# Moving the steps at which gathered rows are let go and summed in a product-key attention layer

**Trace summary.** One profiled execution on the slowest core, in us unless ns is written; L12 is line 12 of the kernel. 1 busy time (PEld: TensorE's weight loads), 2 busy tenths in 40 slices (PEclk: granted clock), 3 DMA queues, 4 the chain that ended last, 5 costly groups with the idle time before them and its releaser, 6 DMA issues.

```text
span 5354.8 us, 95954 instructions
## 1 busy us (share of the span) xinstructions
PE 4184.7 (78%) x24372; PEld 2594.6 (48%) x24372; DVE 4268.5 (80%) x16637; ACT 2267.5 (42%) x5431; POOL 3186.0 (59%) x3410
## 2 busy tenths in 40 slices
PE   5666666517888888888888888888888888888897
PEld 4444443204455555555555555555555555555565
DVE  4566666598898979897989797979797989797932
ACT  3333333203444444444444444444444444444454
POOL 0011110036777777777777777777777777777773
PEclk8655555758999999999999999999999999999999
DMA  1000000202333232323232323232323232323231
GB/s 47 1 0 0 0 0 0 54 24 73 84 84 88 80 85 78 89 74 89 78 90 75 89 79 85 78 88 79 83 80 87 80 83 82 87 80 85 78 98 38
DMA packets 157914, 354.87 MB, mean 66 GB/s; under 512 B 71716, under 2 KB 75812, under 8 KB 156968
## 3 DMA queue, kind: packets, MB, share of 16 engines
q0 software_dynamic: 96912, 200.31, 14.3%
q1 hardware_dynamic: 60440, 148.26, 9.2%
HBM read 345.68 MB, written 4.61 MB: 65 GB/s over the span
## 4 chain that ended last, share of the span: by engine, by line
DVE 43%; PE 17%; issue 17%; ACT 1%; POOL 1%; DVEq 1%; DMA 0%; ACTq 0%; POOLq 0%
PE ps L952 17%; DVE topi L1377 6%; DVE w L1563 5%; DVE eq L1500 4%; DVE top L1371 4%; DVE sc L1383 3%; DVE eq L1508 2%; DVE hot L1530 2%; DVE cs L1383 2%; DVE sm L1573 2%; DVE idxf L1539 2%; DVE fin L1371 1%; DVE hot L1535 1%; DVE left L1341 1%; DVE posi L1377 1%
## 5 line engine op out<-in xcount | busy, mean ns | idle before, releaser
L940 POOL DMA_INDIRECT rows<-table_dram,idxT x3024 | 3098.6, 1025 | 1147.0 <-issue 766.4
L952 PE MATMUL ps<-w,dtab 128*128 128x375 f32 x4096 | 1526.8, 496 | 0.0
L1563 DVE SCALAR_TENSOR_TENSOR w<-ps,ex 128x750 f32<-128x750 f32 x1024 | 955.9, 933 | 526.2 <-PE ps L952 465.2
L952 PEld LDWEIGHTS ps<-w,dtab 128*128 128x128 f32 x4096 | 787.6, 200 | 364.0 <-issue 60.0
L1230 ACT ACTIVATE ex<-ps 128x750 f32<-128x750 f32 x1024 | 817.4, 798 | 321.9 <-PE ps L952 303.2
L952 PE MATMUL ps<-rank_dense,half 128*128 128x375 bf16 x1920 | 477.7, 331 | 556.5 <-DVE w L1563 554.9
L952 PEld LDWEIGHTS ps<-rank_dense,half 128*128 128x128 bf16 x1920 | 148.1, 98 | 1022.3 <-DVE w L1563 873.0
L952 PE MATMUL ps<-parts,half 128*128 128x375 bf16 x2176 | 561.2, 341 | 42.0 <-issue 23.5
L470 POOL COPY states<-n_h 64x32 f32 (+1 forms) x375 | 76.2, 203 | 846.2 <-DVE n_h L459 846.2
L363 PE MATMUL ps<-h_moving,early 128*64 128x32 f32 x2250 | 316.7, 297 | 241.3 <-DVE h_moving L456 241.3
L363 PEld LDWEIGHTS ps<-h_moving,early 128*64 128x64 f32 x2250 | 266.8, 218 | 433.0 <-DVE h_moving L456 432.9
(11 more groups left out here) (216 smaller groups left out, 6921.8 us busy)
## 6 DMA issues: line engine op xcount, KB each, us to landing
dtab<-dense_dram SPq DMA_DIRECT2D x256, 512.0 KB, 3.9
rows<-table_dram,idxT POOLq DMA_INDIRECT x3024
xin<-x_dram SPq DMA_DIRECT2D x16, 187.5 KB
half<-halves_dram POOLq DMA_DIRECT2D x1, 1892.0 KB, 13.2
early<-early_dram SPq DMA_DIRECT2D x1, 1800.5 KB, 9.7
rows_in<-hh SPq DMA_DIRECT2D x16, 93.8 KB, 2.2
rows_in<-uu SPq DMA_DIRECT2D x16, 93.8 KB, 2.2
u_front<-rows_in SPq DMA_DIRECT2D x16, 93.8 KB
```

The lines of the kernel that those rows point to most:

```text
L940: nc.gpsimd.indirect_dma_start(out=rows[:, place * GROUP + j, :], out_offset=None, in_=table[:, :], in_offset=bass.IndirectOffsetOnAxis(ap ...
L952: return nc.tensor.matmul(out_, lhsT, rhs, start=start, stop=stop, skip_group_check=open_bank)
L1563: nc.vector.scalar_tensor_tensor(w[:, p % 2, :, :], ps[:, 2:4, 0:T], float(K), ex[:, p % 2, :, :], ALU.is_gt, ALU.mult).then_inc(s_w, 1)
```

**Old kernel.**

| | before |
|---|---|
| time, median of 3 (lowest to highest) | 5348.77 us (5329.91 to 5350.44) |
| profiled execution, its own time | 5356.56 us |
| its span in the trace | 5354.8 us |
| TensorE busy | 4184.7 us (78%) |
| VectorE busy | 4268.5 us (80%) |
| ScalarE busy | 2267.5 us (42%) |
| GpSimd busy | 3186.0 us (59%) |
| gathers (L940), 3024 of them | 3098.6 us busy, 1147.0 us idle before them |
| chain that ended last | VectorE 43%, TensorE 17%, issue 17% |

**Task.**

```python
q = (x @ Wq).reshape(b, n, HEADS, DIM) * DIM ** (-0.5)
kv_scores, indices = _pk(x, Wq_pk, pk_keys)      # top 16 of 16 x 16 sums of two top-16 lists, softmax
ind = indices + offsets[None, None, :, None]     # 8 heads, 4096 rows each
k = jnp.einsum('bnhk,bnhkd->bnhd', kv_scores, keys_table[ind])
v = jnp.einsum('bnhk,bnhkd->bnhd', kv_scores, values_table[ind])
sim = jnp.einsum('bihd,bjhd->bhij', q, k)
attn = jax.nn.softmax(jnp.where(causal, sim, neg), axis=-1)
out = jnp.einsum('bhij,bjhd->bhid', attn, v)
out = out.transpose(0, 2, 1, 3).reshape(b, n, HEADS * DIM)
return out @ Wo
```

**Change tried.** Two numbers move. `EAT_AT`, the earliest step of each unit's sum, was 0, 4, 9, 14, 18, 23, 28, 32, 37, 42, 46, 51 and becomes 0, 2, 7, 13, 18, 23, 29, 34, 39, 45, 50, 55. `FIRST_PACED`, the step of the batch before at which a batch's first gather may go, becomes 52 instead of 48, so every paced gather is let go four steps later. The amount of work on every engine stays.

```diff
-PACE, FIRST_PACED = 3, 48
+PACE, FIRST_PACED = 3, 52
...
-EAT_AT = [u * 56 // (NT * NG) for u in range(NT * NG)]
+EAT_AT = [max(0, (16 * u) // 3 - 3) for u in range(NT * NG)]
```

**Estimate beforehand.** VectorE was taken to bound most of a batch and TensorE the stretch around its turn. The removed wait counted 0 us, moved sums 0 to 17 us, less a little hidden work: close to zero, so 5350 us, range 5305 to 5395 us.

**After the run.** New time over old: 1.0063, so slower.

| | before | after |
|---|---|---|
| time, median (lowest to highest), 10 runs each | 5349.12 us (5329.91 to 5358.02) | 5380.24 us (5375.98 to 5387.08) |
| ratio to before, 95% interval | | 1.0063 [1.0051, 1.0075] |
| span of the profiled execution | 5354.8 us | 5381.9 us |
| TensorE busy | 4184.7 us | 4192.5 us |
| VectorE busy | 4268.5 us | 4268.5 us |

What follows compares the result with a forecast made beforehand.

Steps and rivals of the forecast that it cites:

- "within 0.5%": Whole kernel: time stays within 0.5% of before, with 5350 us taken; chance 0.48.
- the new steps put about one more of them (step 7 instead of 9) at the edge of the TensorE-bound stretch: Around the batch's turn: one more unit's sum of 1.08 us on TensorE, costing 0 to 1.08 us per batch, 0 to 17 us in all.
- The removal of the slot wait: In the VectorE-bound part: a gather's 7.0 us wait for TensorE goes, counted as 0 us because its sum has a fixed step.
- the forecast's way to "faster": Gathers freed from the stall run clear of VectorE's long instructions: some 2 us per batch back, near 5315 us; faster by over 0.5%: 0.25.
- The rival on the slower side: At the turn, later gathers make TensorE wait some 3 us per batch before units 2 and 3, near 5400 us; slower by over 0.5%: 0.27.

**Why the prediction was right in its range and wrong in its likeliest case.**

The forecast was 5350 us, from 5305 to 5395 us, with "within 0.5%" the likeliest; measured were 5380.24 us against 5349.12 us, ratio 1.0063 [1.0051, 1.0075], slower by 0.6%.

(A batch is 64 steps, each with one weight instruction of VectorE, L1563; a unit is 16 gathers or 15, whose rows TensorE sums at one step.)

**The main cause.** The sum of the batch's last unit of gathered rows, 1.07 us on TensorE, moved from step 51, where VectorE is the limit and it was free, to step 57, where TensorE is. The weights of step 59 then come 1.2 us later, in each of the 16 batches: 19 us of the 27 us between the two traces. Moving that one sum alone to step 57 made step 59 longer by the same 1.2 us and the kernel slower by 14 us (ratio 1.0021 [1.0009, 1.0034]). With the change's steps for the early units alone, and the last five units and the pace as before, the kernel took 5353.48 us against 5352.98 us: no cost that can be measured.

**The rest of the 27 us.** By the ends of the weights, the first fifteen batches give 25 us (18 us of step 59, 4 us of step 17, where another sum moved one step ahead, 2 us of step 30, and a net 1 us elsewhere), the last batch takes off 3 us, the part ahead of the first weight adds 1 us and the part behind the last one 4 us. In the first fifteen batches the clock does not explain the difference: its mean there is 0.95 of full speed in both traces. The 4 us at the end are a matter of the clock. The windows that begin 5.5 us behind the last weight and last 10.2 us, before:

```profile
5320.60:5330.80 10.20, 8.43 (x53) 6.63 (x54) 3.34 (x17) 6.87 (x22) 0.00 (x0) 1.00 0.01 2
```

and after:

```profile
5343.90:5354.10 10.20, 9.33 (x35) 7.74 (x35) 2.19 (x11) 4.01 (x14) 0.00 (x0) 0.51 0.00 0
```

The granted clock is 1.00 before, and 0.51 after, nearly all of the stretch at 1.2 GHz instead of 2.4 GHz, and 35 matmuls of the same work are done where there were 53. In the 5.5 us ahead of it TensorE was busy for 3.63 us after and for 3.60 us before, so that stretch does not tell the two apart. The same extra 4 us showed in the traces of three more runs, all with the change's own steps for all sums. What in them brings the lower clock on was not settled.

**Where the prediction failed.** Its step was that "the new steps put about one more of them (step 7 instead of 9) at the edge of the TensorE-bound stretch", worth 0 to 1.08 us per batch, in a sum "close to zero". The size and the mechanism, a sum that costs what it takes where TensorE sets the steps, were right; the place was wrong, and so the term was taken at close to nothing. The sum at step 7 cost nothing, as step 9, whose weights wait for it, is VectorE's: they did not wait for TensorE in any of the batches 1 to 14, before or after. The sum that cost was the last one: the change asks for step 55, which by the profile before is still VectorE's, but the placing moves a piece to the next step with a free bank, and the next one was 57. I had read the two numbers of the change and not where the placing takes them; 1.2 us in 16 batches is 19 us, a little over the 17 us of the upper end of my term. That the time still fell into the range is luck in part: with this term at its upper end the forecast would have been 5367 us, and what the range held above that was for a rival, near 5400 us, that did not occur.

**What held.** The removal of the slot wait, the wait of a unit's first gather for room in `rows`, was forecast at 0 us. The longest wait of a gather for TensorE in a batch fell from 7.0 to 2.1 us, and no step became shorter for it. Freeing GpSimd from that stall also gave VectorE nothing (busy 4268.5 us both times), so the forecast's way to "faster" did not occur; nor did gathers run clear of VectorE's long instructions, as 321 of the 3024 took over 1.2 us after the change and 279 before.

**The rival on the slower side.** I gave as the strongest way to slower that gathers let go four steps later reach the sums of units 2 and 3 too late, at 3 us per batch. It did not happen: the waits of TensorE for gathered rows were 25.3 us before and 20.9 us after in the whole kernel, and 25.3 and 20.6 us of them lie in the last batch. The later pace does cost, and the last batch is the one place where the traces show it clear of scatter. That batch's steps are short, so it ends by its gathers; with the change's sums and the old pace it took 202.5 us and with the new pace 217.0 us. Against 219.8 us before, the gain from the sums' later steps and the later pace's cost nearly cancel. This is why the whole change shows step 59's 19 us almost unmasked, while with the late sum alone and the old pace, where the last batch got 8.7 us shorter, the kernel came out 5 us cheaper than that.

**What stays open.** With the change's sums and the old pace the kernel was at ratio 1.0022 [1.0011, 1.0033], and with the new pace at 1.0063 [1.0051, 1.0075] and, in another job, 1.0077 [1.0060, 1.0093]. That is some 22 to 29 us between them, of which the last batch explains 14.5 us. The kernel before had medians from 5336 to 5353 us in the three jobs, and in single batches steps 1, 2 and 16 differ by up to 4 us between the traces before and after, so part of the remainder can be the scatter of those steps, and part a small cost of the later pace in every batch; neither was shown.

**What to carry to other kernels.**

In a loop with two regimes, a small piece of work has two prices: 1.07 us of TensorE is free in the steps that VectorE fills and costs in full in those that TensorE fills. Before moving it, look at the step at which the scheduler will really put it, with its bank conflicts, rather than at the step that was asked for. A pace that is tuned for the steady batches should also be looked at in the last batch, where the other work is gone and the paced engine may set the end.

**What the runs showed of the hardware that was not expected.**

A gather beside a VectorE multiply of two tensors that both lie in SBUF takes far longer than its usual 0.94 us. The timeline after:

```profile
3269.03 1.82 DVE L1535 TENSOR_TENSOR hot<-hot,ci 125x1600 f32<-125x1600 f32 x1
...
3269.40 2.27 POOL L940 DMA_INDIRECT rows<-table_dram,idxT  x1 [0.96 <-DVE w L1563]
```

The gather begins 0.37 us into the multiply and takes 2.27 us, ending after it, while the multiply takes the 1.82 us that it took before the change too. All 47 gathers in that trace that began during such a multiply took over 1.2 us (median 2.27 us), and all 96 multiplies took 1.81 to 1.83 us, so only GpSimd paid. It is not the length of the instruction: the 75 gathers that began during the reduction of the same 125x1600 tile (L1539, 1.82 us, one input in SBUF) took at most 0.95 us. The Trainium skill, "SBUF — State Buffer", section "SBUF: two separate sides", says that VectorE and GpSimd share a pair of ports as an exclusive lock, which a VectorE instruction with two SBUF inputs holds for its whole length against a GpSimd instruction that reads SBUF. The 2.27 us beside 0.94 us, and the reduction without such a price, agree with that if the gather counts as such an instruction; it takes its row numbers from `idxT` in SBUF, but no run here tests which of its accesses waits.

The products of a unit's sum overlap. For the last unit, 15 gathers, the trace after has 30 matmul records of a median of 273 ns each; they end within 1.07 us in a row of their own, not the 8.2 us of thirty such times one after the other. The kernel sends them in turn to four groups of 32 columns, and the records start in fours, some 7 ns apart within a four and some 110 ns from the start of one four to the next; no run here sent them otherwise.

The length of a batch has a scatter of its own: in one trace of the kernel before, batches 1 to 14 took between 254.3 and 262.2 us.
